# A transformer block's kernel: EPS as a third triple of the moments' merger, a factor folded into the gated product, and a new order of steps

## The chip, the cores and the metric

The kernel runs on all 8 cores of one Trainium2 chip; each core computes 4 of the 32 sequences (items) and no core waits for another. The time is device microseconds of the slowest core, the median of several runs. All times below are microseconds unless marked otherwise.

## The reference, cut to what matters

x is [32, 128, 128] (items, tokens, features), the context has the same shape, heads are 16 of 8 features. Three residual stages follow one another, each on a layernorm of x:

```python
def _layernorm(x, eps=1e-05):
    m = jnp.mean(x, axis=-1, keepdims=True); v = jnp.var(x, axis=-1, keepdims=True)
    return (x - m) / jnp.sqrt(v + eps)
# act_quant: s = 127 / clip(max|x|, 1e-5); round(x*s) / s          per token
# weight_quant: s = 1 / clip(mean|w|, 1e-5); clip(round(w*s), -1, 1) / s
# bitlinear(x, w) = act_quant(x) @ weight_quant(w).T
x = x + self_attention(_layernorm(x))           # its own layernorm with gamma and beta, window of 32 keys, residual inside
x = x + cross_attention(_layernorm(x), ctx, ctx)  # 16 heads, no projections
def ffn(x):
    g = bitlinear(x, w_gate); u = bitlinear(x, w_up)      # 128 -> 512
    h = jnp.square(jax.nn.relu(g)) * u
    return bitlinear(h, w_down)                           # 512 -> 128
x = x + ffn(_layernorm(x))
```

## The kernel before, in words

**Tiling.** An item is one 128x128 tile, tokens on partitions. A core has items 0 to 3 (`B` = 4). Item 0 is a group of its own in the opening, items 1 to 3 are the second group, so that `z.0`, `zT.0`, `xn.0`, `kp.0`, `qp.0` work on item 0 and `z.1` to `qp.1` on the three others together. The eight PSUM banks are named `p10`, `p11`, `p20`, `p21` (scores), `pv`, `a`, `b`, `c`; a semaphore `filled` and one `taken` per bank keep PE and its readers apart.

**Order.** `ORDER_TEXT` is one list of all steps, `step.item` or `step.item.part`. Each engine's block calls `run`, which goes through the list and carries out the steps for which that engine has a function, so the list fixes the order on each engine's queue and nothing else; what one engine needs of another it awaits by a semaphore inside the step. A step that is moved in the list changes only its place among the steps of its own engine. The ordinal of every fill of a bank (`nth`) is computed from the list too.

**The steps of an item.** Opening: `sstats` (DVE L969 on: moments and two variances), `spow` (POOL, power -1/2), `z` (DVE, normalised x), `zT` (PE transposition), `xn` (ACT, with gamma and beta), `kp`, `qp`, `v` (PE projections), `kc`, `qc`, `vtake` (ACT copies), `km` (keys masked by heads; DVE for item 0, POOL L417 for the others). `hmask` makes the head mask on DVE. `const`, `aconst` and `fill` make constants and fill buffers; `aconst.0.1` (ACT L527) is four copies of the window's mask, which `s1m` (PE L677) writes into the score banks as two 512-column products. `sbase` (POOL) is the residual's base. `warm` (PE L814) is a product of zeros that nothing reads.

Self attention: `s1m`, `s1` (PE L698, 32 small products an item), `smax` (DVE L1000), `sneg` (PE L709, subtracts the maxima in the bank), `sexp` (ACT), `sT` (PE), `stake` (ACT), `spv` (PE L731), `snorm` (DVE), `sOn`, `sonT`, `sP` (PE, ACT, PE), `x1` (DVE L1028, x after the stage).

Cross attention: `xstats` (DVE, `moments`), `xpow` (POOL L447), `xq` (DVE, normalised), then `xhi`, `xrest`, `xmid`, `xlow` split q into three bf16 parts in slots (ACT and POOL by turns), `qT` (PE L872), `qtake.g` and `qtake.g.1` (ACT L584, two halves), `c1` (PE L750, scores for the maxima), `cmax` (DVE L1007, four an item), `c2`, `cneg` (PE L763, L771), `cexp` (ACT L600), `cpv` (PE L793), `ctake`, `cOT`, `cnorm`, `x2` (POOL; DVE for item 3). The keys are split in the same way on POOL: `ctx.0` to `ctx.0.3` (L424 to L430) make parts 1, 2 and 3, and `kstack` on SP's queue (L326) sends them to their slots by 6, 4 and 2 transfers of 64 KB. The first `c1` waits for all twelve (`k_stacked`). `ctx.0.4` fills the values, `wsum`, `wcross`, `wmean` give the weights' means, and `wround.0` to `wround.0.8` (POOL L466 to L471) round the three weights in three stages each; the down product needs all nine.

Feed-forward: `fstats` (DVE, `moments`), `centre` (POOL L504; DVE for item 3), `fpow` (POOL L476, L478), `fmax`, `great`, `inv`, `shift` (DVE), `fprod` (POOL, three small products that give the item's factor f, `f_small[:, g, 5:6]`), `xqT`, `xqtake`, `gate`, `relu`, `square`, `up`, `gated` (DVE L1091), `hmax` (L1096), `hgreat` (L1104), `hinv` (L1109), `hfac` (L1113), `hshift` (ACT L629; DVE L1120 for item 3), `hT` (PE L906), `htake` (ACT L634), `dn` (PE L915), `y` (DVE L1126), `store` (SP).

The gate and up weights are rounded to -1, 0, 1 and x is an integer in the product, so the hidden values lack one factor per token, f; `hgreat` multiplies the maximum by f, and `hfac` gives 127 f / (the greatest) as the scale of `hshift`.

## Time and profile before

| | |
|---|---|
| median of 3 runs | 65.19 (65.18 to 65.22) |
| profiled execution: its time | 65.03 |
| its span on the slowest core (cores 62.6 to 63.3) | 63.3 |
| PE busy, 934 products | 54.7 (86%) |
| DVE busy, 145 instructions | 44.9 (71%) |
| ACT busy, 95 | 43.2 (68%) |
| POOL busy, 87 | 37.2 (59%) |

The span is from the first to the last instruction of the core; the execution's time has 1.7 more around it. A timeline row gives the start, the duration of a merged group, engine, line, operation, what it writes and reads, how many instructions, and in brackets how long the engine had been idle and which engine's work ended the wait. A group of several instructions that follow closely is one row, so its duration is the sum of the starts' distances and of the last one's length.

### The profile page before, as it was taken

To read this page: it belongs to the slowest core of one execution; us is meant where nothing else is said; L and a number is where in the kernel's file an instruction comes from. 1 tells how busy PE (TensorE), PEld (TensorE's weight loads), DVE (VectorE), ACT (ScalarE), POOL (GpSimd) and SP (SyncE) were. 2 spreads that over 40 slices of the span, in tenths; PEclk is the share of its full clock that TensorE was granted. 3 is DMA by queue.
4 is the path that set the end of the run, shared out by engine and by line. 5 is a ranking of instruction groups with operands and counts; after the bars stand their busy time and mean duration, and the time that the engine had idled before them with its cause. 6 is when DMAs were issued, how large, how long until landed. Compare 5 with 4: busy or idle time off the path is not lost.

```text
span 63.3 us, 2324 instructions; the slowest of 8 cores (62.6 to 63.3 us)
## 1 busy us (share of the span) xinstructions
PE 54.7 (86%) x934; PEld 33.8 (53%) x939; DVE 44.9 (71%) x145; ACT 43.2 (68%) x95; POOL 37.2 (59%) x87
## 2 busy tenths in 40 slices
PE   2999989999999999996999999999979876768920
PEld 0314534663655764865787778778755421236510
DVE  3440869805723943975999799878999999999540
ACT  5642305693751967996799599699698376999620
POOL 4677079977999876251346345567498848830000
PEclk9999999999999999999999999999999999999999
DMA  0649871035500036510000000000000000000121
GB/s 0 169 136 261 275 277 43 19 98 77 61 14 0 10 99 78 67 16 0 10 0 0 16 0 0 10 0 0 0 0 10 0 0 0 0 0 0 41 83 41
DMA packets 2314, 3.02 MB, mean 48 GB/s; under 512 B 256, under 2 KB 1920, under 8 KB 2304
## 3 DMA queue, kind: packets, MB, share of 16 engines
q1 hardware_dynamic: 2304, 2.89, 19.4%
q8 instruction: 7, 0.11, 0.8%
q14 instruction: 3, 0.02, 0.2%
HBM read 1.84 MB, written 0.26 MB: 33 GB/s over the span
## 4 chain that ended last, share of the span: by engine, by line
PE 59%; DVE 15%; ACT 10%; POOL 6%; issue 6%; POOLq 0%
PE bank_p L698 8%; PE bank_p L719 5%; PE bank_pv L793 4%; PE bank_b L731 4%; DVE c_neg L1007 4%; PE bank_pv L814 4%; PE bank_p L771 4%; PE bank_p L750 3%; PE bank_p L677 3%; PE bank_p L709 3%; PE bank_c L844 2%; PE bank_b L832 2%; PE bank_a L872 2%; ACT hidden L629 2%; PE bank_b L862 2%
## 5 line engine op out<-in xcount | busy, mean ns | idle before, releaser
L1007 DVE TENSOR_REDUCE c_neg<-bank_p 128x4 bf16<-128x512 f32 x16 | 10.4, 683 | 0.8 <-PE bank_p L750 0.6
L814 PE MATMUL bank_pv<-zeros 128*128 128x512 bf16 x25 | 9.2, 449 | 1.5 <-DVE strip L931 1.2
L600 ACT ACTIVATE c_exp<-bank_p 128x512 f32<-128x512 f32 x16 | 8.9, 598 | 2.0 <-PE bank_p L771 1.9
L1000 DVE TENSOR_REDUCE s_neg<-bank_p 128x8 bf16<-128x512 f32 x8 | 5.2, 686 | 4.3 <-PE bank_p L698 4.3
L589 ACT ACTIVATE s_exp<-bank_p 128x512 f32<-128x512 f32 x8 | 4.7, 604 | 2.7 <-PE bank_p L709 2.6
L698 PE MATMUL bank_p<-s_km,s_q 32*32 32x256 f32 x128 | 5.3, 386 | 0.5
L771 PE MATMUL bank_p<-ident_b,c_neg 128*128 128x128 bf16 x64 | 5.5, 220 | 0.1
L814 PEld LDWEIGHTS bank_pv<-zeros 128*128 128x128 bf16 x29 | 3.0, 111 | 3.7 <-issue 1.5
L793 PE MATMUL bank_pv<-c_exp,c_v 128*18 128x128 f32 x128 | 4.6, 275 | 0.0
L719 PE MATMUL bank_p<-ident,s_exp 128*128 128x128 f32 x32 | 4.6, 276 | 0.0
L584 ACT COPY c_q<-bank_a 128x512 bf16<-128x512 bf16 x8 | 4.5, 597 | 0.0
L594 ACT COPY s_pT<-bank_p 128x512 f32<-128x512 f32 x8 | 4.4, 595 | 0.1
L771 PEld LDWEIGHTS bank_p<-ident_b,c_neg 128*128 128x128 bf16 x64 | 3.8, 98 | 1.1 <-DVE c_neg L1007 0.3
L451 POOL TENSOR_TENSOR c_qrest<-c_qn,c_qslots 128x128 f32<-128x128 f32 x4 | 1.7, 427 | 4.2 <-ACT c_qslots L567 4.2
L719 PEld LDWEIGHTS bank_p<-ident,s_exp 128*128 128x128 f32 x32 | 3.7, 141 | 0.8 <-issue 0.6
L447 POOL TENSOR_TENSOR c_rstd<-c_var,minus_half 128x1 f32<-128x1 f32 x4 | 2.2, 558 | 3.1 <-DVE c_var L967 3.1
L750 PE MATMUL bank_p<-c_k,c_q 48*128 48x128 bf16 x64 | 3.3, 218 | 0.7 <-issue 0.7
L559 ACT COPY s_v<-bank_c 64x192 f32<-64x192 f32 x8 | 2.6, 330 | 1.7 <-PE bank_c L844 1.6
L763 PE MATMUL bank_p<-c_q,c_k 48*128 48x128 bf16 x64 | 3.2, 218 | 0.4 <-ACT c_exp L600 0.4
L793 PEld LDWEIGHTS bank_pv<-c_exp,c_v 128*18 128x18 f32 x128 | 3.0, 97 | 0.8 <-ACT c_exp L600 0.2
L417 POOL TENSOR_TENSOR s_km<-s_k,head_mask 128x512 f32<-128x512 f32 x3 | 3.1, 1038 | 0.3 <-ACT s_k L549 0.3
L389 POOL TENSOR_TENSOR s_rstd<-s_var,minus_half 128x1 f32<-128x1 f32 (+1 forms) x2 | 1.4, 706 | 3.0 <-DVE s_var L982 3.0
(146 smaller groups left out, 138.8 us busy)
## 6 DMA issues: line engine op xcount, KB each, us to landing
w<-in_w_second SPq DMA_DIRECT2D x1, 832.0 KB, 7.1
c_k<-c_kparts SPq DMA_DIRECT2D x12, 64.0 KB
c_kT<-in_ctx_t SPq DMA_DIRECT2D x1, 256.0 KB, 4.3
c_kn<-in_ctx_k SPq DMA_DIRECT2D x1, 256.0 KB, 7.3
out<-y_out SPq DMA_DIRECT2D x4, 64.0 KB, 1.6
w<-in_w_first SPq DMA_DIRECT2D x1, 193.0 KB, 2.5
x_in<-in_x SPq DMA_DIRECT2D x1, 192.0 KB, 3.7
x_in<-in_x SPq DMA_DIRECT2D x1, 64.0 KB, 1.9
```

The source lines that it names most:

```text
L584: nc.scalar.copy(c_q[:, g, i * n:(i + 1) * n, :], view[:, i * n:(i + 1) * n, :])\
L589: nc.scalar.activation(s_exp[:, g, i, :], bank[f"p1{i}"][:], ACT.Exp, scale=SCALE)\
L594: nc.scalar.copy(s_pT[:, g, i, :], bank[f"p2{i}"][:]).then_inc(taken[f"p2{i}"], 1)
L600: nc.scalar.activation(c_exp[:, g % 2, i, :], bank[name][:], ACT.Exp, scale=SCALE)\
L698: last = mm(columns[block_(b)], s_q[group(r), g * S + b * WINDOW:g * S + (b + 1) * WINDOW], s_km[group(r), g, :, first_key(b):first_key(b) ...
L719: last = tr(bank[f"p2{i}"][:, at], s_exp[:, g, i, at], ident[:])
L750: last = mm(bank[f"p1{odd}"][:, j * S:(j + 1) * S], c_q[half(h), g, h // 2, :], c_k[half(h), h // 2, g * S:(g + 1) * S], start=True, stop= ...
L771: last = mm(bank[name][:, j * S:(j + 1) * S], c_neg[:, g, n:n + 1].to_broadcast([128, S]), ident_b[:], start=False, stop=True, skip_group_ ...
L793: last = mm(bank["pv"][VC * j:VC * j + PAIR, two * S:(two + 1) * S], c_v[:, g].rearrange("p h c -> p (h c)")[:, first:first + PAIR], cross ...
L814: mm(bank["pv"][:], zeros[:, 0:128], zeros[:], start=True, stop=True, skip_group_check=True)
L1000: V.tensor_reduce(s_neg[:, g, i * 2 * HPC:(i + 1) * 2 * HPC], bank[name][:].rearrange("p (j k) -> p j k", k=NEAR), AX.X, ALU.max, negate=T ...
L1007: V.tensor_reduce(c_neg[:, g, i * HPC:(i + 1) * HPC], bank[name][:].rearrange("p (j k) -> p j k", j=HPC), AX.X, ALU.max, negate=True).then ...
```

## The change

- `moments` no longer adds EPS to the variance in a third DVE instruction. The statistics of a token are now nine numbers, `bn[:, 0 or 1, g, 0:9]`: two triples (count, mean, count times variance) from the statistics instruction and a third, set once to (0, 0, 128 EPS), so that the merger's variance has EPS in it. It goes for the moments of the cross attention and of the feed-forward (8 instructions). Two fills on POOL, in `fill.0.3`, set the third triple; the first `xstats` waits for them.
- The item's factor f enters the gated product: `gated` becomes a three-operand instruction, (hidden times f) times up, and so waits for `fprod`. `hgreat` multiplies by 1/127 in place of f, with one constant changed in `wmean`, and `hfac` is gone (4 instructions). `hshift` waits for `hinv` and takes its result.
- The list of steps is another one. Nothing else differs: the number of matmuls, of warm ones too (29), of ACT instructions and of transfers is the same.

What the new list moves on each engine, against the old one:

- **PE**: `s1m.0` behind `qp.0`, one warm product more ahead of `zT.0`; `zT.1` ahead of three warm products and both `sneg` of item 0; `sT.0.1` between `kp.1` and `qp.1`, `sT.0` behind `qp.1` (`sT.0` stood ahead of both, `sT.0.1` behind); `spv.0`, `spv.0.1` and a warm product ahead of `v.1`; `sT.1` and `wcross` ahead of `s1m.2`, `v.2` behind `sT.1.1`; `sT.2` ahead of `s1.3`; `sP.1`, `sneg.3` and `qT.0` ahead of `sneg.3.1`; `sT.3` ahead of `c1.0` (it was `sT.3.1`). In the tail `gate.1` and `up.1` ahead of the warm products, `hT.0` behind `up.3`, and the warm product between `dn.1` and `hT.3` behind `hT.3`.
- **DVE**: `hmask` ahead of `sstats.0`; `sstats.1` ahead of `km.0`; the maxima of a pair swapped in several places; `wmean` behind `snorm.0`; `xstats.3` ahead of `cmax.1.2`; `xq.2` between `cmax.0.2` and `cmax.0.3`; `gated.0` ahead of `inv.1`; `hgreat.0` ahead of `cnorm.3`, `hinv.0` ahead of `centre.3`; `gated.3` ahead of `hinv.2`; `y.0` ahead of `hinv.3`.
- **ACT**: `xn.0` ahead of `aconst.0.1`; `xn.1` ahead of `vtake.0` and of both exponentials of item 0 (it stood between these two); `sexp.1`, `sexp.1.1` ahead of `vtake.1`; `stake.2` ahead of `xmid.0`; `qtake.0` ahead of the second exponential of item 3; `sonT.3` ahead of `cexp.0.3`; `hshift.0` ahead of `relu.2`.
- **POOL**: `fill.0.3` from the first place to behind `fill.0.4`; `spow.0` ahead of `const.0.2`; `ctx.0`, `ctx.0.1`, `ctx.0.2` one behind another ahead of `sbase.0.2` and `km.1` (the last two of them stood behind `km.2` and `km.3`); `fill.0.5` behind `km.1`; the `wround` steps from `.3` on earlier (`wround.0.7` ahead of `centre.0`), the last one behind `fprod.3`; `fprod.0` ahead of `x2.1`.
- **SP**: the same order.

```diff
+BN = 6 + 3
@@ ORDER_TEXT @@
-fill.0.3 warm.0 sstats.0 warm.0.1 warm.0.2 warm.0.3 const.0 aconst.0 const.0.1 const.0.2 warm.0.4 warm.0.5
-aconst.0.1 hmask.0 spow.0 fill.0.4 s1m.0 sbase.0 z.0 zT.0 xn.0 warm.0.6 kp.0 km.0 qp.0 v.0 qc.0 s1.0 s1.0.1 sstats.1
-warm.0.7 fill.0.5 smax.0 warm.0.8 spow.1 z.1 warm.0.9 warm.0.10 warm.0.11 sbase.0.1 sneg.0 vtake.0 sbase.0.2 ctx.0
-smax.0.1 warm.0.12 sbase.1 sbase.1.1 sexp.0 zT.1 xn.1 warm.0.13 sneg.0.1 sT.0 kp.1 sexp.0.1 qp.1 kc.1 wsum.0 sT.0.1
-vtake.0.1 qc.1 s1m.1 wcross.0 stake.0 wmean.0 km.1 s1.1 kstack.0 s1.1.1 wround.0 v.1 fill.0.1 km.2 spv.0 stake.0.1
...
+warm.0 const.0 warm.0.1 warm.0.2 const.0.1 warm.0.3 hmask.0 sstats.0 warm.0.4 warm.0.5 spow.0 z.0 warm.0.6 zT.0
+aconst.0 warm.0.7 xn.0 sstats.1 kp.0 km.0 const.0.2 sbase.0 qp.0 aconst.0.1 fill.0.4 s1m.0 qc.0 fill.0.3 v.0 s1.0
+spow.1 s1.0.1 warm.0.8 z.1 zT.1 warm.0.9 xn.1 sbase.0.1 smax.0.1 warm.0.10 smax.0 warm.0.11 sneg.0.1 sneg.0 vtake.0
+kp.1 sexp.0.1 sT.0.1 ctx.0 sexp.0 qp.1 kc.1 sT.0 vtake.0.1 ctx.0.1 ctx.0.2 s1m.1 sbase.0.2 qc.1 stake.0 km.1 s1.1
+wsum.0 stake.0.1 s1.1.1 spv.0 spv.0.1 smax.1 smax.1.1 kstack.0 warm.0.12 sneg.1 sbase.1 v.1 fill.0.1 sneg.1.1 sexp.1
...
-x2.3 up.1 shift.2 fstats.3 warm.3.2 xqT.2 centre.3 hgreat.0 fmax.3 relu.1 square.1 warm.3.3 warm.3.4 fpow.3 xqtake.2
-gated.1 warm.3.5 great.3 hinv.0 inv.3 hfac.0 gate.2 wround.0.7 shift.3 wround.0.8 relu.2 up.2 square.2 hmax.1 xqT.3
-warm.3.6 gated.2 hgreat.1 xqtake.3 hmax.2 gate.3 hinv.1 fprod.2 hshift.0 hgreat.2 hT.0 relu.3 up.3 hfac.1 square.3
-hinv.2 warm.3.7 htake.0 gated.3 hfac.2 fprod.3 hmax.3 dn.0 hgreat.3 hshift.1 hshift.2 hinv.3 hT.1 hT.2 y.0 warm.3.8
-hfac.3 htake.1 htake.2 dn.1 hshift.3 warm.3.9 store.0 y.1 hT.3 dn.2 store.1 y.2 htake.3 dn.3 y.3 store.2 store.3
...
+fstats.3 warm.3 relu.1 xqT.2 hinv.0 warm.3.1 square.1 centre.3 fmax.3 warm.3.2 fpow.3 gated.1 xqtake.2 warm.3.3
+fprod.2 great.3 inv.3 shift.3 gate.2 hshift.0 warm.3.4 up.2 hmax.1 fprod.3 warm.3.5 relu.2 square.2 gated.2 hgreat.1
+wround.0.8 xqT.3 xqtake.3 gate.3 relu.3 hmax.2 up.3 hinv.1 hT.0 square.3 htake.0 warm.3.6 hgreat.2 hshift.1 gated.3
+hinv.2 hshift.2 dn.0 warm.3.7 hT.1 htake.1 hmax.3 hgreat.3 hT.2 y.0 dn.1 hinv.3 htake.2 hshift.3 y.1 hT.3 warm.3.8
+htake.3 dn.2 warm.3.9 y.2 store.0 dn.3 y.3 store.1 store.2 store.3
@@ -220,9 +223,9 @@
         s_onT = sb("s_onT", [128, B, S])
 
         x1 = sb("x1", [128, B, D])
-        c_bn = sb("c_bn", [128, B, 6])
+        bn = sb("bn", [128, 2, B, BN])
+        c_bn, f_bn = bn[:, 0], bn[:, 1]
         c_mv = sb("c_mv", [128, B, 2])
-        c_var = sb("c_var", [128, B, 1])
         c_rstd = sb("c_rstd", [128, B, 1])
         c_qn = sb("c_qn", [128, B, D])
         c_kT = sb("c_kT", [128, B * S])
@@ -241,9 +244,7 @@
         c_o = sb("c_o", [128, B, D])
 
         x2 = sb("x2", [128, B, D])
-        f_bn = sb("f_bn", [128, B, 6])
         f_mv = sb("f_mv", [128, B, 2])
-        f_var = sb("f_var", [128, B, 1])
         f_rstd = sb("f_rstd", [128, B, 1])
         f_small = sb("f_small", [128, B, 8])
         xc = sb("xc", [128, B, D])
@@ -261,7 +262,7 @@
         consts_set, table_in = sem("consts_set"), sem("table_in")
         head_mask_set, unseen_set, ident_b_set = sem("head_mask_set"), sem("unseen_set"), sem("ident_b_set")
         sv_set, cv_set, slots_zero, ones_set = sem("sv_set"), sem("cv_set"), sem("slots_zero"), sem("ones_set")
-        sv_ones = sem("sv_ones")
+        sv_ones, bn_tail = sem("sv_ones"), sem("bn_tail")
         w_summed, w_meaned, w_rounded = sem("w_summed"), sem("w_meaned"), sem("w_rounded")
         zeros_set = sem("zeros_set")
         s_stats, s_powed, z_ready = sem("s_stats"), sem("s_powed"), sem("z_ready")
@@ -279,12 +280,11 @@
         f_great, f_factor = sem("f_great"), sem("f_factor")
         f_shifted, f_scaled = sem("f_shifted"), sem("f_scaled")
         h_squared, h_maxed, h_great, h_inverse = sem("h_squared"), sem("h_maxed"), sem("h_great"), sem("h_inverse")
-        h_factor = sem("h_factor")
         h_shifted, last_h_shifted = sem("h_shifted"), sem("last_h_shifted")
         written = sem("written")
 
 
-        N_CSTATS, N_FSTATS, N_FPOWS, N_FSCALED = 3, 3, 2, 3
+        N_CSTATS, N_FSTATS, N_FPOWS, N_FSCALED = 2, 2, 2, 3
         W_MEANS, W_STAGES = 5, 3
 
         def items_of(p):
@@ -377,6 +377,8 @@
                              0.0).then_inc(slots_zero, 1)
                 elif i == 3:
                     G.memset(ones[:], 1.0).then_inc(ones_set, 1)
+                    G.memset(bn[:].rearrange("p t b c -> p (t b) c")[:, :, 6:8], 0.0).then_inc(bn_tail, 1)
+                    G.memset(bn[:].rearrange("p t b c -> p (t b) c")[:, :, 8:9], D * EPS).then_inc(bn_tail, 1)
                 else:
 
                     items = slice(0, 1) if i == 4 else slice(1, B)
@@ -444,7 +446,7 @@
 
             def xstats(g, i):
                 pool.wait_ge(c_stats, N_CSTATS * (g + 1))
-                G.tensor_tensor(c_rstd[:, g, :], c_var[:, g, :], minus_half[:, 0:1], ALU.pow).then_inc(c_powed, 1)
+                G.tensor_tensor(c_rstd[:, g, :], c_mv[:, g, 1:2], minus_half[:, 0:1], ALU.pow).then_inc(c_powed, 1)
 
             def xsplit(g, i):
                 pool.wait_ge(c_hi, g + 1)
@@ -473,9 +475,9 @@
             def fpow(g, i):
 
                 pool.wait_ge(f_stats, N_FSTATS * (g + 1))
-                G.tensor_tensor(f_rstd[:, g, :], f_var[:, g, :], minus_half[:, 0:1], ALU.pow).then_inc(f_powed, 1)
+                G.tensor_tensor(f_rstd[:, g, :], f_mv[:, g, 1:2], minus_half[:, 0:1], ALU.pow).then_inc(f_powed, 1)
                 pool.wait_ge(f_powed, N_FPOWS * g + 1)
-                G.tensor_scalar(f_small[:, g, 2:3], f_var[:, g, :], f_rstd[:, g, :], EPS, ALU.mult, ALU.mult)\
+                G.tensor_scalar(f_small[:, g, 2:3], f_mv[:, g, 1:2], f_rstd[:, g, :], EPS, ALU.mult, ALU.mult)\
                     .then_inc(f_powed, 1)
 
             def fq(g, i):
@@ -625,9 +627,9 @@
             def h_shift(g, i):
                 if g == LAST:
                     return
-                act.wait_ge(h_factor, g + 1)
+                act.wait_ge(h_inverse, g + 1)
                 nc.scalar.activation(hidden[:, g, :], hidden[:, g, :], ACT.Identity, bias=ROUND,
-                                     scale=h_small[:, g, 3:4]).then_inc(h_shifted, 1)
+                                     scale=h_small[:, g, 2:3]).then_inc(h_shifted, 1)
 
             def h_turn(g, i):
                 act.wait_ge(filled[bank_of("hT", g)], nth(bank_of("hT", g), "hT", 0, g) + 1)
@@ -955,16 +957,14 @@
                 V.tensor_scalar(wc[:, 1:2], wmean[:, 2:3], 1.0 / 127.0, None, ALU.mult).then_inc(w_meaned, 1)
                 dve.wait_ge(w_meaned, 3)
                 V.tensor_scalar(wc[:, 3:4], wc[:, 1:2], EPS, None, ALU.mult).then_inc(w_meaned, 1)
-                V.tensor_scalar(wc[:, 2:3], wc[:, 0:1], wmean[:, 1:2], wc[:, 1:2], ALU.mult, ALU.mult)\
+                V.tensor_scalar(wc[:, 2:3], wc[:, 0:1], wmean[:, 1:2], wmean[:, 2:3], ALU.mult, ALU.mult)\
                     .then_inc(w_meaned, 1)
 
-            def moments(g, src, bn, mv, var, signal, n):
-
-                V.bn_stats(bn[:, g, :], src[:, g, :]).then_inc(signal, 1)
-                dve.wait_ge(signal, n * g + 1)
-                V.bn_aggr(mv[:, g, :], bn[:, g, :]).then_inc(signal, 1)
-                dve.wait_ge(signal, n * g + 2)
-                V.tensor_scalar(var[:, g, :], mv[:, g, 1:2], EPS, None, ALU.add).then_inc(signal, 1)
+            def moments(g, src, stats, mv, signal):
+
+                V.bn_stats(stats[:, g, 0:6], src[:, g, :]).then_inc(signal, 1)
+                dve.wait_ge(signal, 2 * g + 1)
+                V.bn_aggr(mv[:, g, :], stats[:, g, :]).then_inc(signal, 1)
 
             def sstats(p, i):
                 items, before = items_of(p), stats_before(p)
@@ -1029,7 +1029,9 @@
 
             def xstats(g, i):
                 dve.wait_ge(taken["b"], nth("b", "sP", 0, g) + 1)
-                moments(g, x1, c_bn, c_mv, c_var, c_stats, N_CSTATS)
+                if g == 0:
+                    dve.wait_ge(bn_tail, 2)
+                moments(g, x1, c_bn, c_mv, c_stats)
 
             def normalise_x1(g, i):
                 dve.wait_ge(c_powed, g + 1)
@@ -1050,7 +1052,7 @@
                     dve.wait_ge(last_summed, 1)
                 else:
                     dve.wait_ge(c_summed, g + 1)
-                moments(g, x2, f_bn, f_mv, f_var, f_stats, N_FSTATS)
+                moments(g, x2, f_bn, f_mv, f_stats)
 
             def centre(g, i):
                 if g != LAST:
@@ -1088,7 +1090,9 @@
 
                 dve.wait_ge(h_squared, g + 1)
                 dve.wait_ge(filled[bank_of("up", g)], nth(bank_of("up", g), "up", 0, g) + 1)
-                V.tensor_tensor(hidden[:, g, :], hidden[:, g, :], bank[bank_of("up", g)][:], ALU.mult)\
+                dve.wait_ge(f_scaled, N_FSCALED * (g + 1))
+                V.scalar_tensor_tensor(out=hidden[:, g, :], in0=hidden[:, g, :], scalar=f_small[:, g, 5:6],
+                                       in1=bank[bank_of("up", g)][:], op0=ALU.mult, op1=ALU.mult)\
                     .then_inc(taken[bank_of("up", g)], 1)
 
             def h_max(g, i):
@@ -1100,24 +1104,18 @@
 
 
                 dve.wait_ge(h_maxed, g + 1)
-                dve.wait_ge(f_scaled, N_FSCALED * (g + 1))
-                V.tensor_scalar(h_small[:, g, 1:2], h_small[:, g, 0:1], f_small[:, g, 5:6], wc[:, 3:4],
+                V.tensor_scalar(h_small[:, g, 1:2], h_small[:, g, 0:1], 1.0 / 127.0, wc[:, 3:4],
                                 ALU.mult, ALU.max).then_inc(h_great, 1)
 
             def h_inverted(g, i):
                 dve.wait_ge(h_great, g + 1)
                 V.reciprocal(h_small[:, g, 2:3], h_small[:, g, 1:2]).then_inc(h_inverse, 1)
 
-            def h_factored(g, i):
-                dve.wait_ge(h_inverse, g + 1)
-                V.tensor_scalar(h_small[:, g, 3:4], h_small[:, g, 2:3], f_small[:, g, 5:6], 127.0, ALU.mult, ALU.mult)\
-                    .then_inc(h_factor, 1)
-
             def h_shift(g, i):
                 if g != LAST:
                     return
-                dve.wait_ge(h_factor, g + 1)
-                V.tensor_scalar(hidden[:, g, :], hidden[:, g, :], h_small[:, g, 3:4], ROUND, ALU.mult, ALU.add)\
+                dve.wait_ge(h_inverse, g + 1)
+                V.tensor_scalar(hidden[:, g, :], hidden[:, g, :], h_small[:, g, 2:3], ROUND, ALU.mult, ALU.add)\
                     .then_inc(last_h_shifted, 1)
 
             def y_sum(g, i):
@@ -1132,7 +1130,7 @@
                  "smax": near_maxima, "cmax": maxima, "snorm": snorm, "x1": sadd, "xstats": xstats, "xq": normalise_x1,
                  "cnorm": cnorm, "x2": x2_sum, "fstats": fstats, "centre": centre, "fmax": f_max, "great": great,
                  "inv": inverse, "shift": shift, "gated": gated, "hmax": h_max,
-                 "hgreat": h_greatest, "hinv": h_inverted, "hfac": h_factored, "hshift": h_shift, "y": y_sum})
+                 "hgreat": h_greatest, "hinv": h_inverted, "hshift": h_shift, "y": y_sum})
 
 
 def kernel(x, ctx_1024, L0_attn_gamma, L0_attn_beta, L0_attn_W_qkv, L0_attn_W_out, L0_ffn_w_gate, L0_ffn_w_up,
```

## Rows read from the trace of the kernel before

**Rows 1.** The page: the span, and the chain that ended last by engine

```profile
span 63.3 us, 2324 instructions; the slowest of 8 cores (62.6 to 63.3 us)
...
PE 59%; DVE 15%; ACT 10%; POOL 6%; issue 6%; POOLq 0%
```

**Rows 2.** Timeline from 0 to 16 (start us, us, engine, line; what ended the idle before)

```profile
1.69 0.42 SPq L335 DMA_DIRECT2D x_in<-in_x  x1
...
2.94 1.04 ACT L527 COPY unseen<-strip 32x64 bf16<-32x64 bf16 x4 [0.47 <-POOL strip L348]
...
4.03 1.04 PE L677 MATMUL bank_p<-unseen,ident_b 128*128 128x512 bf16 x2
...
5.32 0.46 ACT L535 ACTIVATE xnT<-bank_a,w 128x128 f32<-128x128 f32 x1 [1.34 <-PE bank_a L822]
...
6.53 0.69 DVE L995 TENSOR_TENSOR s_km<-bank_b,head_mask 128x512 f32<-128x512 f32 x1 [2.01 <-PE bank_b L832]
...
6.65 0.57 PE L844 MATMUL bank_c<-w,xnT 128*64 128x64 f32 x12
...
7.14 0.67 DVE L973 BATCH_NORM_STATS2 s_bn<-x_in 128x6 f32<-128x128 f32 x3
...
7.28 1.45 PE L698 MATMUL bank_p<-s_km,s_q 32*32 32x256 f32 x32
...
8.38 0.86 POOL L389 TENSOR_TENSOR s_rstd<-s_var,minus_half 128x3 f32<-128x3 f32 x1 [2.41 <-DVE s_var L982]
...
9.38 0.85 DVE L987 TENSOR_SCALAR z<-x_in,s_mv,s_rstd 128x128 f32<-128x128 f32 x3
...
10.29 0.55 PE L822 MATMUL bank_a<-ident,z 128*128 128x128 f32 x3
...
13.43 0.59 PE L677 MATMUL bank_p<-unseen,ident_b 128*128 128x512 bf16 x2
...
14.20 1.45 PE L698 MATMUL bank_p<-s_km,s_q 32*32 32x256 f32 x32
```

**Rows 3.** Timeline: the keys' transfers, the first cross scores

```profile
20.76 3.87 SPq L326 DMA_DIRECT2D c_k<-c_kparts  x6
...
29.02 0.25 PEld L750 LDWEIGHTS bank_p<-c_k,c_q 48*128 48x128 bf16 x8 [0.90 <-ACT c_q L584]
```

**Rows 4.** Timeline of DVE: mergers of statistics and what follows them

```profile
7.73 0.30 DVE L976 BATCH_NORM_AGGREGATE s_mv<-s_bn 128x2 f32<-128x6 f32 x3
...
45.46 0.18 DVE L965 BATCH_NORM_AGGREGATE f_mv<-f_bn 128x2 f32<-128x6 f32 x1
...
45.75 0.25 DVE L1016 RECIPROCAL c_rs<-bank_b 128x16 f32<-128x16 f32 x1
```

**Rows 5.** Timeline from 41 to 45: POOL's chain and DVE's wait for it

```profile
41.56 0.40 POOL L504 TENSOR_TENSOR xc<-x,f_mv 128x128 f32<-128x128 f32 x1 [0.40 <-DVE f_mv L965]
...
42.88 0.21 DVE L1074 TENSOR_SCALAR f_small<-f_small 128x1 f32<-128x1 f32 x1 [0.41 <-POOL f_small L478]
...
44.28 0.61 POOL L471 TENSOR_SCALAR wq<-w 128x512 bf16<-128x512 f32 x1
```

**Rows 6.** Timeline from 54 to 59: the tail

```profile
54.41 0.71 ACT L629 ACTIVATE hidden<-hidden,h_small 128x512 f32<-128x512 f32 x1
...
58.41 0.21 DVE L1113 TENSOR_SCALAR h_small<-h_small,f_small 128x1 f32<-128x1 f32 x1
```

**Rows 7.** DMA issues by line: KB each, median us to landing

```profile
x_in<-in_x SPq DMA_DIRECT2D x1, 192.0 KB, 3.7
```

**Rows 8.** Stretches: the transfers' data (last columns: DMA share, GB/s)

```profile
27.50:28.00 0.50, 0.50 (x34) 0.47 (x24) 0.18 (x2) 0.50 (x2) 0.41 (x1) 1.00 0.00 0
```

**Rows 9.** Timeline of DVE: a two-operand and a three-operand form from PSUM

```profile
26.48 0.29 DVE L1028 TENSOR_TENSOR x<-bank_b,base 128x128 f32<-128x128 f32 x1
...
58.14 0.35 DVE L1126 SCALAR_TENSOR_TENSOR y_out<-bank_c,h_small,x 128x128 f32<-128x128 f32 x1
```

**Rows 10.** Stretches: PE busy, then POOL and granted clock, from 4 to 5

```profile
4.00:5.00 1.00, 0.97 (x3) 0.45 (x4) 0.41 (x1) 0.00 (x0) 1.00 (x4) 1.00 0.20 54
```

34 lines of the change are left out of this document (17 added, 17 removed).

## The prediction

> **What bounds the kernel now.** I read the page first: the chain that ended last is 59% PE, 15% DVE and 10% ACT [rows 1], so no engine alone sets the time; PE sets the order of work and waits at a few places for the others. I then read the timeline from the start, looking for those places. The first is the opening: until the masked keys of items 1 to 3 are there, PE fills its queue with warm matmuls, and the scores of item 1 start only at 14.20 [rows 2]. The second is the start of the cross attention: PE stands idle before its first scores, whose weights load at 29.02 after an idle 0.90 [rows 3]. The third is the stretch from 41 to 54, in which DVE is busy nearly throughout, with short chains to POOL and back [rows 4, 5]. The last is the end of item 3, a plain chain over PE, ACT and DVE [rows 6]. About 0.2% of the time, 0.13 us, is what a measurement of this kernel can tell from no change.
>
> **The opening, step by step.** The new order puts the statistics of items 1 to 3 ahead of the masked keys of item 0 on DVE. Their x was issued at 1.69 [rows 2] and lands 3.7 later [rows 7], at 5.4. The statistics last from 7.14 to about 8.3, when POOL's power starts [rows 2]: 1.16. So they run from 5.45 to 6.6, the masked keys (0.69) follow to 7.3, as late as before (7.22), and the power (0.86) runs from 6.7 to 7.55. The normalised x, three instructions of 0.85 together as now, can follow at 7.6 and be done at 8.45; it was done at 10.2.
> Against that, the four copies that make the mask (1.04) now lie behind the copy of the first transposed x on ACT, which ends at 5.78 and gains 0.1 or so: 5.7 to 6.7. PE's mask matmuls, moved behind the projections of q and k, start at 6.75. They issue over some 0.45, the values' projections over 0.5 (they take 0.57 at 6.65), and item 0's scores start at 7.7 instead of 7.28: 0.4 lost. The scores end at 9.2, and the transposition of items 1 to 3 follows at 9.4 instead of 10.29: 0.9 won. It isn't kept whole. Between the projection of k and item 1's mask PE now does both transpositions of item 0's exponentials where it did one (0.45 more, four products), and ACT both exponentials ahead of the copy of k. I get the copy of k and POOL's masked keys behind it some 0.4 earlier, and so item 1's scores at 13.8 instead of 14.20 [rows 2]. **Gain here: 0.4.**
> From there to 24 much of this goes. Ahead of item 2's scores PE now also does one transposition of item 1 (0.45), a warm matmul (0.2) and the weights' sum (0.15), and less of the values of item 2 (0.5). The scores, maxima and exponentials of an item are a latency chain of their own. By adding them up I get item 2 some 0.1 to 0.2 earlier and the split of q for item 0 at 24.0, 0.1 earlier. **Left: 0.1.**
>
> **The keys' transfers.** The last six of the twelve transfers that stack the key parts are issued from 20.76 on and occupy the queue for 3.87, to 24.63; no data moves after 27.5 [rows 8], and the first cross scores load at 29.02, 0.9 after the last ACT work that they need [rows 3]. What they then lack is not in the row; a transfer's completion, 1.5 after its last data, is the one thing left that they wait for.
> The change moves the two steps that split the second part directly behind the first, at some 8.7 to 10.4, in POOL's idle time, so that four of those six issues go out behind the first six, by 15.4. Two are left, behind the third part (some 21.9): with 0.65 each they are out by 23.2, 1.4 sooner, and with the same 4.4 from the last issue to use they are there at 27.6. Then PE is next late: its own queue and the ACT copy of q. That copy is moved ahead of one exponential (0.5), and the transposition of the other half ahead of the scores costs nothing new; I place the scores at 28.2, 0.85 sooner. On the way to the first cross exponential a wait for the maxima of that pair takes back a quarter. **Shift there, all in: 0.6**, between 0.1 (ACT, nearly full from 24 on, binds) and 0.9.
>
> **Cross stage.** Each moments triple loses its third instruction. The merger starts at 45.46 and, with the addition between them, the next independent instruction at 45.75 [rows 4]. Three mergers in a row take 0.30, a tenth each [rows 4], so without the addition the next could start at some 45.56: 0.19 each, eight times. It counts only where DVE ends last: that is so between 41 and 52, and of the four that stand there I count two, 0.4. The merger reads nine numbers for six; between nothing and half its 0.18 again (0.09), I take 0.01, by the tenth per start. The two new fills are at most 0.2 on POOL at about 6 us, ahead of a wait to 6.7, which hides them; without that cover they would delay the power by as much.
> POOL pays: a rounding step of 0.61 moves into the 0.40 of idle ahead of the centring at 41.56 [rows 5], so centring, power and the factor that DVE already awaited 0.41 at 42.88 come 0.2 to 0.3 later against the rest. The three products of the factor now lie ahead of the next sum of x2, 1.0 long, but that sum has such a margin. Saved 0.4, lost 0.3, and 0.2 more of the shift waits behind PE: **I carry 0.5** to item 3's last normalisation.
>
> **Gated product and tail.** The product becomes a three-operand form. That form takes 0.35 at 128 columns from PSUM, the two-operand form 0.29 [rows 9]: 0.06 more if it is a fixed part, 0.24 if it grows with 512 columns. I take 0.06, since both stream the same columns; two of the four lie on the path, 0.12. It also waits for the factor of POOL; by POOL's order this is ready half a microsecond or more ahead in all four, as the last rounding moves behind it, and the last down product has the cover of a hidden turned and copied. The factor times 127 (0.21 at 58.41 [rows 6]) goes, four times, and with the first two small steps of item 0 moved ahead DVE's stretch before the last shift is shorter by about 0.3. ACT's shift of item 0 (at 54.41, between the last copy of x and item 3's relu [rows 6]) moves ahead of item 2's relu; item 3's relu, which followed it, still waits for its own matmul, so by itself this gives nothing. The last transposition still stands behind item 1's down product on PE, which hides most of what the shorter chain at 58.41 gives. **Tail: 0.3 won, less 0.1: 0.2.**
>
> **Sum.** 0.5 + 0.2 = 0.7. The profiled execution was 65.03 for a span of 63.3 [rows 1], so it would be 64.3; the median of the runs, 65.19, stands 0.16 above it, and on its scale I forecast 64.5.
>
> **Rivals.**
> Further shift: the keys' 0.9 is kept whole and all four last additions count (0.8). Then 1.3 is won: 63.9. For it: DVE is the last to end in most of that stretch. Against: POOL's later factor.
> Nothing left: ACT, with hardly a gap from 24 to 31, binds, so only 0.1 of the keys' gain survives, and the tail's 0.2 is eaten by the three-operand form at its upper bound and by POOL: 65.1, no change. For it: DVE, ACT and PE are all near full there. Against: the idle 0.90 there [rows 3] is idle of PE ahead of work that the rest follows.
> Slower, by the clock at the start: the mask pair takes 1.04 at 4.03 and 0.59 at 13.43 [rows 2], so PE runs at the lower of its two levels (1.2 for 2.4 GHz) at first, though the records grant 1.00 and show it busy for 0.97 of the microsecond from 4 to 5 [rows 10], warm matmuls and the mask pair back to back. Now the mask pair is gone from there, PE stands idle for about half a microsecond ahead of the first transposition, and for more ahead of the mask. If the higher level comes only after item 0's scores, the mask and the values ahead of them last twice as long (0.45 and 0.5 more) and the following transposition and projections 0.45 more: 1.4 lost less the 0.7, so 65.9. The Trainium skill (TensorE: Matmul & The Clock Gate, What's actually happening) says that the slow state is the default and that activity releases it, which speaks against this change. It decides the sign from half of that on, 0.7. Against it: the gap is short and the warm matmuls stay.
> That DVE's edits bring nothing since they are hidden is in the first two.
>
> **Chances.** Forecast (64.1 to 64.9) 0.53, further shift 0.18, nothing left 0.15, slower clock 0.14. Faster by over 0.2% is the first two and a little of the third, 0.73; within it 0.11; slower 0.16. The range leaves out the worse half of the clock's case and the best tenth: 63.6 to 65.5.
>
> **What would show it.** The first cross scores at 28.2 or earlier with no idle ahead of them; item 1's scores at 13.8 and item 0's near 7.7; the start of cross exponentials near 31.2; no gap of DVE over 0.5 ahead of the factor at 42.3; gated products of 0.74. Wrong would be: matmuls of the opening still twice as long at 8, an idle PE ahead of the cross scores, or DVE waiting for POOL's factor in a gated product.

## The result, and the profile after

The changed kernel takes 67.39 (median of four runs, 66.81 to 69.72) against 65.2 before (65.18, 65.19, 65.22 and one of 68.25): a ratio of 1.031, with a 95% interval of 1.019 to 1.042. I had forecast 64.5 and a range up to 65.5. The ratios in this text leave a kernel's long executions out, and the kernel before has them too: in 31 of its 49 executions beside the experiments one or two cores come 3 late (medians of its three lots 67.95, 65.41 and 68.02, of all 67.94; best 64.98). So 67.39 is 2.2 above an execution of the kernel before in which every core is on time, but not above its median over all 49. What four executions do say is that none of them came near the forecast, and why is in their cores. So I count cores as well as runs.

The profiled execution took 69.72. Of its page, the span, the granted clock in 40 slices and the chain by engine:

```profile
span 68.0 us, 2310 instructions; the slowest of 8 cores (62.1 to 68.0 us)
...
PEclk9999999999999955999999999999999999999999
...
PE 70%; ACT 9%; DMA 6%; DVE 5%; issue 5%; SPq 1%; ACTq 0%
```

PE has 70% of the chain, where it had 59% [rows 1], and two slices show half the clock. But the cores differ, as they hardly did before (62.6 to 63.3). Span and mean granted clock of each core after:

```profile
core 0: 62.6 us, clock 1.000
core 1: 62.1 us, clock 1.000
core 2: 62.7 us, clock 1.000
core 3: 63.5 us, clock 0.999
core 4: 68.0 us, clock 0.975
core 5: 65.3 us, clock 0.999
core 6: 64.4 us, clock 1.000
core 7: 63.7 us, clock 1.000
```

Cores 0 to 2 are half a microsecond *faster* than before's typical 63.1, and core 1 a whole one. The slowest of eight sets the time, and that is core 4. The opening on its PE (timeline):

```profile
4.53 0.47 PE L824 MATMUL bank_a<-ident,z 128*128 128x128 f32 x1
4.79 0.63 PE L816 MATMUL bank_pv<-zeros 128*128 128x512 bf16 x1
5.71 0.80 PE L834 MATMUL bank_b<-xnT,w 128*128 128x128 f32 x2 [0.28 <-ACT xnT L537]
...
6.73 1.06 PE L679 MATMUL bank_p<-unseen,ident_b 128*128 128x512 bf16 x2
7.72 0.91 PE L846 MATMUL bank_c<-w,xnT 128*64 128x64 f32 x12
8.56 2.34 PE L700 MATMUL bank_p<-s_km,s_q 32*32 32x256 f32 x32
11.23 0.85 PE L824 MATMUL bank_a<-ident,z 128*128 128x128 f32 x3 [0.33 <-issue]
```

And the same of core 1 in the same execution:

```profile
5.58 0.49 PE L834 MATMUL bank_b<-xnT,w 128*128 128x128 f32 x2 [0.20 <-ACT xnT L537]
...
6.51 0.61 PE L679 MATMUL bank_p<-unseen,ident_b 128*128 128x512 bf16 x2 [0.22 <-ACT unseen L529]
7.05 0.57 PE L846 MATMUL bank_c<-w,xnT 128*64 128x64 f32 x12
7.55 1.45 PE L700 MATMUL bank_p<-s_km,s_q 32*32 32x256 f32 x32
...
9.16 0.49 PE L824 MATMUL bank_a<-ident,z 128*128 128x128 f32 x3
```

Same instructions, the same order, 1.6 times the duration: on core 4 item 0's scores take 2.34 instead of 1.45, and the transposition of items 1 to 3 starts 2.1 later. The mask pair at 6.73 takes 1.06, as it took 1.04 at 4.03 before, where the clock had not risen [rows 2]. Read off such lengths and the first entry of the granted clock, the clock rose between 4.1 and 6.3 on all eight cores before; after, it rose by 5.9 on cores 0 to 3 and at about 5.5 on core 6, but at 9.5 on core 7 and at 14 on cores 4 and 5. (On core 6 only the lengths tell.) A core's own gaps don't say whether it will be one of them: core 5, which rose at 14, had PE idle for 0.19 ahead of the first transposition and 0.16 behind it, core 1, which rose in time, for 0.15 and 0.20.

Core 4 then lost the clock again. The row of PE just before, and its stretches (PE, PEld, DVE, ACT, POOL busy; granted clock; DMA share; GB/s):

```profile
22.71 0.40 PE L700 MATMUL bank_p<-s_km,s_q 32*32 32x256 f32 x1 [0.93 <-issue]
```

```profile
22.00:24.00 2.00, 1.29 (x19) 0.53 (x20) 0.00 (x0) 0.59 (x2) 2.00 (x2) 1.00 0.03 8
24.00:26.00 2.00, 2.00 (x17) 1.49 (x18) 1.29 (x2) 1.00 (x3) 0.06 (x1) 0.52 0.13 33
26.00:28.00 2.00, 2.00 (x49) 1.28 (x49) 0.78 (x3) 1.27 (x4) 0.37 (x1) 0.62 0.12 33
```

After a stretch with PE idle for 0.7 of 2.0 it grants about half, from 24.1 to 27.5. The idle time stands in the middle of item 2's scores, and the profile shows nothing that PE waits for. Cores 3 and 6 have the same gap (0.96 and 0.70) and kept their clock; cores 0, 1, 2, 5 and 7 don't have it. Its cause stays open; cores 3 and 6 have spans of 63.5 and 64.4, where cores 0 to 2 have 62.1 to 62.7.

So there are two faults of the clock: a rise that comes late (I call a core **late** when its span is 65 or more with a mean clock above 0.98) and a **fall** afterwards (mean clock 0.98 or less). This is a label by span. In the profiled executions the lengths of the products bear it out for each core that has it (core 5 here, two cores of kernel 3, two of kernel 4, one of kernel 6); in the others it is an inference. In the four executions 8 of 32 cores were late and 3 had fallen. By the Trainium skill (TensorE: Matmul & The Clock Gate, What's actually happening) the low state is the default, which activity releases, and the number of slow matmuls varies between runs of one kernel. The traces agree and add that it varies between the cores of one execution: the same instructions take 1.45 on core 1 and 2.34 on core 4.

Where the clock did rise in time, the forecast can be read step by step. Core 1, first before and then after:

```profile
28.83 0.26 PEld L750 LDWEIGHTS bank_p<-c_k,c_q 48*128 48x128 bf16 x8 [0.77 <-ACT c_q L584]
```

```profile
28.04 0.22 PEld L752 LDWEIGHTS bank_p<-c_k,c_q 48*128 48x128 bf16 x8 [0.17 <-issue]
...
42.10 0.21 DVE L1076 TENSOR_SCALAR f_small<-f_small 128x1 f32<-128x1 f32 x1 [0.60 <-POOL f_small L480]
...
44.49 0.20 DVE L967 BATCH_NORM_AGGREGATE f_mv<-bn 128x2 f32<-128x9 f32 x1
...
44.70 0.26 DVE L1016 RECIPROCAL c_rs<-bank_b 128x16 f32<-128x16 f32 x1
...
51.45 0.74 DVE L1094 SCALAR_TENSOR_TENSOR hidden<-hidden,f_small,bank_c 128x512 f32<-128x512 f32 x1
```

The cross scores load at 28.04 for 28.83, with 0.17 ahead of them instead of 0.77. Core 1 is the best case: on cores 0 and 2, on time too, they load at 28.62 and 28.65 for 28.87 and 28.89. DVE awaits POOL's factor for 0.60 instead of 0.41 [rows 5]. The merger over nine numbers takes 0.20 for 0.18, and the next instruction follows 0.21 after its start instead of 0.29 [rows 4]. The gated product takes 0.74; the two-operand form took 0.67 to 0.69 before.

### The profile page after: what moved, and what is told of

It reads as the page before. It is cut to its first block, busy times and chain, and to the rows that moved or that the text cites. A ratio compares the mean times of both kernels' runs of the same rounds, so it can differ in the third digit from the quotient of the medians.

```text
span 68.0 us, 2310 instructions; the slowest of 8 cores (62.1 to 68.0 us)
## 1 busy us (share of the span) xinstructions
PE 59.2 (87%) x933; PEld 36.1 (53%) x939; DVE 43.7 (64%) x133; ACT 43.2 (64%) x95; POOL 37.1 (55%) x89
## 4 chain that ended last, share of the span: by engine, by line
PE 70%; ACT 9%; DMA 6%; DVE 5%; issue 5%; SPq 1%; ACTq 0%
PE bank_p L700 10%; PE bank_p L721 6%; DMA w<-in_w_first 6%; PE bank_p L773 5%; PE bank_pv L795 5%; PE bank_pv L816 4%; PE bank_c L846 4%; PE bank_p L711 4%; PE bank_p L752 3%; PE bank_p L679 3%; PE bank_b L733 3%; ACT c_exp L602 3%; PE bank_p L765 3%; PE bank_a L874 3%; PE bank_b L834 2%
## 5 line engine op out<-in xcount | busy, mean ns | idle before, releaser
L816 PE MATMUL bank_pv<-zeros 128*128 128x512 bf16 x25 | 10.1, 490 | 1.2 <-DVE strip L933 1.2
L700 PE MATMUL bank_p<-s_km,s_q 32*32 32x256 f32 x128 | 6.6, 447 | 1.3 <-issue 0.9
L537 ACT ACTIVATE xnT<-bank_a,w 128x128 f32<-128x128 f32 (+1 forms) x2 | 1.1, 564 | 7.6 <-PE bank_a L824 4.9
L721 PE MATMUL bank_p<-ident,s_exp 128*128 128x128 f32 x32 | 5.3, 290 | 0.1
L449 POOL TENSOR_TENSOR c_rstd<-c_mv,minus_half 128x1 f32<-128x1 f32 x4 | 2.2, 560 | 5.2 <-DVE c_mv L967 5.2
L700 PEld LDWEIGHTS bank_p<-s_km,s_q 32*32 32x32 f32 x128 | 1.6, 111 | 4.7 <-PE bank_p L700 2.2
L711 PE MATMUL bank_p<-s_neg,ident_b 128*128 128x512 bf16 x8 | 3.7, 490 | 0.2 <-DVE s_neg L1000 0.2
L846 PEld LDWEIGHTS bank_c<-w,xnT 128*64 128x64 f32 x48 | 2.5, 194 | 2.1 <-issue 1.4
```

What stands on the lines that cost most here:

```text
L700: last = mm(columns[block_(b)], s_q[group(r), g * S + b * WINDOW:g * S + (b + 1) * WINDOW], s_km[group(r), g, :, first_key(b):first_key(b) ...
L711: mm(bank[f"p1{i}"][:], ident_b[:], s_neg[:, g, i * 2 * HPC:(i + 1) * 2 * HPC].unsqueeze(2).to_broadcast([128, 2 * HPC, NEAR]), start=Fals ...
L721: last = tr(bank[f"p2{i}"][:, at], s_exp[:, g, i, at], ident[:])
L816: mm(bank["pv"][:], zeros[:, 0:128], zeros[:], start=True, stop=True, skip_group_check=True)
L846: last = mm(bank["c"][odd * HALF:(odd + 1) * HALF, w * HALF:(w + 1) * HALF], tokens, by_half[:, odd], start=True, stop=True, skip_group_ch ...
```

## The experiments

My theory after the result: the moved mask pair (two 512-column products, 1.04 at the lower level) was what kept PE at work until the clock rose; without it some core misses the rise. Rivals: the new arithmetic, the new steps behind the opening, or a disturbance that has nothing to do with the kernel. The last two columns count cores over all executions of a kernel. The kernel before has late cores as well, so the question is how many: 0.25 of the cores after, 0.11 before.

| kernel | runs: median (lowest to highest) | late | fallen |
|---|---|---|---|
| after | 4: 67.39 (66.81 to 69.72) | 8 of 32 | 3 |
| before, beside the experiments | 49: 67.95; 65.41; 68.02 (best 64.98) | 43 of 392 | 1 |
| 1 after, mask back | 12: 67.6 (64.8 to 69.08) | 1 of 96 | 29 |
| 2 after, more warm products | 8: 66.33 (64.66 to 69.36) | 0 of 64 | 7 |
| 3 before, mask moved | 4: 68.11 (67.94 to 69.28) | 9 of 32 | 1 |
| 4 before, new arithmetic | 7: 68.48 (65.53 to 68.72) | 8 of 56 | 0 |
| 5 as 1, gap filled | 6: 66.42 (65.85 to 70.01) | 0 of 48 | 6 |
| 6 before, keys early | 6: 67.45 (64.44 to 68.64) | 5 of 48 | 0 |
| 7 before, one more warm product | 12: 65.36 (64.98 to 68.46) | 1 of 96 | 0 |
| 8 as 1, statistics back | 7: 68.57 (66.98 to 70.22) | 0 of 56 | 30 |
| 9 joined | 6: 64.89 (64.57 to 65.04) | 0 of 48 | 0 |
| 10 joined, old arithmetic | 6: 65.66 (65.41 to 66.38) | 0 of 48 | 0 |
| 11 before with 6 and 7 | 6: 65.04 (64.67 to 65.5) | 0 of 48 | 0 |
| 12 as 8, more warm products | 6: 68.15 (66.41 to 69.29) | 8 of 48 | 8 |

**1. The mask back in its place.** All of the change, but the mask pair ahead of item 0's transposition again (with its making, `const.0.2` and `aconst.0.1`, earlier as well, and `warm.0.7` behind `zT.1`).

```diff
-hmask.0 sstats.0 warm.0.4 warm.0.5 spow.0 z.0 warm.0.6 zT.0 aconst.0 warm.0.7 xn.0
-km.0 const.0.2 sbase.0 qp.0 aconst.0.1 fill.0.4 s1m.0 qc.0
+hmask.0 sstats.0 warm.0.4 warm.0.5 const.0.2 spow.0 z.0 s1m.0 zT.0 warm.0.6 aconst.0 aconst.0.1 xn.0
+km.0 sbase.0 qp.0 fill.0.4 qc.0
```

> The changed kernel with one thing undone: the window mask's making on POOL and ACT and its two 512-column products on PE stand where they stood before, ahead of the first transposition, and one warm product is moved behind the transposition of items 1 to 3. Theory A (the change lets PE's clock stay at the lower level on some cores, because the two mask products no longer follow the warm ones): all eight cores reach the higher level by 6.5, as before, no core's span is over 63, and the time is 64.2 to 64.7, 0.990 of before. Rival B (the new order is slower by itself, in the self attention or the cross stage, and the clock at the start is a side show): the time stays above 66. Rival C (the slow runs are the chip's own disturbance of that hour): the time is like the changed kernel's fastest run of the same hour, 66.8.

Late cores go from 8 of 32 to 1 of 96, and the best execution, with all eight spans between 61.6 and 63.1, takes 64.80: some of the gain is there once the rise is. But it is one execution of twelve; 29 cores fell later, at mean clocks of 0.945 to 0.974, and the ratio, from the two shortest executions, is 0.999 (0.990 to 1.008). The edit cures the first fault and leaves the second. In that best execution, which is the profiled one, no core fell; its core 4 ahead of item 0's scores:

```profile
7.78 1.45 PE L700 MATMUL bank_p<-s_km,s_q 32*32 32x256 f32 x32 [1.07 <-DVE s_km L995]
```

PE stands for 1.07 because the masked keys of item 0 now wait behind the statistics of items 1 to 3, whose x landed late: the statistics started at 5.96 on this core, after DVE had waited 1.40 for it.

**2. More warm products in the changed kernel.** The mask stays where the change put it.

```diff
-zT.0 aconst.0 warm.0.7 xn.0
+zT.0 aconst.0 warm.0.7 warm.0.19 xn.0
-qp.0 aconst.0.1 fill.0.4 s1m.0
+qp.0 warm.0.20 warm.0.21 aconst.0.1 fill.0.4 s1m.0
```

> The changed kernel with three more warm products and nothing else: one between the first transposition and the projection of k, two behind the projection of q, ahead of the mask. They do no work that anything reads. Theory A: PE has no gap of over 0.2 between 1.2 and 7, most or all cores reach the higher level by 7, and the time is 64.3 to 65.0, although PE has more to do. If one or two cores still come late in some executions, the time scatters between 64.5 and 67. Rival B: more work on PE ahead of the projections makes it slower still, 67.5 or more. Rival C: no difference from the changed kernel, 66.8 to 67.5.

None of 64 cores was late: it isn't the mask pair as such, but work of PE in that place. Two of eight executions are free of both faults and short, 64.66 and 64.73, and the ratio of 0.992 (0.990 to 0.995) is theirs alone. Seven cores fell, and the median of 66.33 is well above what I expected.

**3. The mask pair moved in the kernel before**, with two of its warm products drawn forward, one to each side of the transposition.

```diff
-aconst.0.1 hmask.0 spow.0 fill.0.4 s1m.0 sbase.0 z.0 zT.0 xn.0 warm.0.6 kp.0 km.0 qp.0 v.0
+aconst.0.1 hmask.0 spow.0 fill.0.4 sbase.0 z.0 warm.0.6 zT.0 warm.0.7 xn.0 kp.0 km.0 qp.0 s1m.0 v.0
```

> The kernel before with one thing of the change: the two mask products moved behind the projection of q on PE, one warm product in their place and one behind the first transposition; the making of the mask stays where it was. Theory A: it has the changed kernel's fault in full. Some cores still run the scores of item 0 at the lower level (2.3 for the 32 products, against 1.45), their spans are 2 to 3 longer, and the time is 66.5 to 68.5. Rival B (the fault lies in the rest of the new order): the time is 65.2 to 65.5, and all cores are at the higher level by 6.5.

Of 32 cores 9 are late, as in the changed kernel (8 of 32); of the kernel before in the same lot it was 17 of 160. All four executions have a late core, so the ratio of 1.043 (1.040 to 1.047) sets executions with one against executions of the kernel before without; against the median of all its executions in that lot, 67.95, kernel 3's 68.11 is no different. Three cores of its profile, and core 1's opening:

```profile
core 1: 66.3 us, clock 1.000
core 2: 63.6 us, clock 1.000
core 3: 63.3 us, clock 0.992
```

```profile
4.75 0.47 PE L822 MATMUL bank_a<-ident,z 128*128 128x128 f32 x1 [0.35 <-DVE z L987]
...
6.79 1.06 PE L677 MATMUL bank_p<-unseen,ident_b 128*128 128x512 bf16 x2
7.79 0.91 PE L844 MATMUL bank_c<-w,xnT 128*64 128x64 f32 x12
8.62 2.34 PE L698 MATMUL bank_p<-s_km,s_q 32*32 32x256 f32 x32
```

This one move on PE makes late cores more frequent, without any other part of the change. The price is here too: 66.3 against 63.3, so **3.0 for a core that misses the rise**, and the clock of core 1 came at 13.7. Note that its mean clock reads 1.000: the records begin with the rise, so only the lengths (2.34 for 1.45) tell of it.

**4. The arithmetic alone**, in the order of before (`hfac` dropped from the list, everything else as it was).

```diff
-N_CSTATS, N_FSTATS, N_FPOWS, N_FSCALED = 3, 3, 2, 3
+N_CSTATS, N_FSTATS, N_FPOWS, N_FSCALED = 2, 2, 2, 3
...
-V.tensor_tensor(hidden[:, g, :], hidden[:, g, :], bank[bank_of("up", g)][:], ALU.mult)\
+dve.wait_ge(f_scaled, N_FSCALED * (g + 1))
+V.scalar_tensor_tensor(out=hidden[:, g, :], in0=hidden[:, g, :], scalar=f_small[:, g, 5:6],
+                       in1=bank[bank_of("up", g)][:], op0=ALU.mult, op1=ALU.mult)\
```

> The changed kernel's arithmetic (EPS as a third triple, the factor in the gated product, no factor step) in the order of before. Theory A: the arithmetic is worth what the sum says of DVE alone, 0.3 to 0.5, so 64.7 to 64.9, and the clock of all cores rises as before. Rival B (the three-operand product or the wait for POOL's factor costs more than the saved steps): 65.3 or more. Rival D (all of it is hidden in this order, which was laid out for the longer steps): 65.1 to 65.25.

The median core takes 63.8 against 63.1 before, and the best execution 65.53 against 65.19: in the old order the arithmetic loses 0.3 to 0.7. (The ratio, 1.013, has an interval of 1.000 to 1.026, from three executions.) I had expected a gain of 0.3 to 0.5. DVE on core 1:

```profile
55.00 0.75 DVE L1094 SCALAR_TENSOR_TENSOR hidden<-hidden,f_small,bank_c 128x512 f32<-128x512 f32 x1 [0.97 <-POOL f_small L493]
```

Item 2's gated product waits 0.97 for the factor, whose three products stand behind the last rounding (`wround.0.8`) on POOL in the old list. That is the wait for which I had looked in the new order and which its POOL order avoids.

**5. The gap of kernel 1 filled** with three warm products between the values and item 0's scores.

```diff
-fill.0.3 v.0 s1.0
+fill.0.3 v.0 warm.0.19 warm.0.20 warm.0.21 s1.0
```

> The kernel with the mask put back, with three warm products more, between the values' projections of item 0 and its first scores, where PE stood idle for 0.5 to 1.6. Theory A (in the kernel with the mask put back the clock falls again on some cores because PE stands idle right after it rose, and the long executions come from that): hardly a core has a mean granted clock of 0.975 or less (it was some 3 in 10 of them), and most executions lie between 64.2 and 64.9. Rival B (the fall comes from another stretch of the new order, further back): as many cores as before have 0.975 or less, and the median stays at 67 to 68. Rival C (the warm products delay the scores and nothing else): fast executions of 65.0 to 65.3.

The falls went from 29 of 96 cores to 6 of 48, so the gap seems to count, but they did not end. One is in the profile: core 5 stood idle for 1.05 ahead of item 0's scores, which still wait for x, and its clock fell at 10.7. Nor is the clock all: three executions without a late or fallen core took 65.85 to 66.22, their slowest cores 64.1 to 64.5, and the ratio is 1.015 (1.010 to 1.019). What these cores lost was not looked into.

**6. The keys' steps alone moved** in the kernel before.

```diff
-km.1 s1.1 kstack.0
+km.1 ctx.0.1 ctx.0.2 s1.1 kstack.0
...
-sneg.2 ctx.0.1 smax.2.1 km.3 x1.0 vtake.2.1 ctx.0.2 sneg.2.1
+sneg.2 smax.2.1 km.3 x1.0 vtake.2.1 sneg.2.1
```

> The kernel before with one part of the change alone: the two POOL steps that make the second part of the keys stand right behind item 1's masked keys, so that four of the last six transfers go out earlier. Theory A (the first cross scores wait for the transfers): the idle of 0.7 ahead of the first cross scores goes, and the fast executions come down by 0.3 to 0.6, to 64.6 to 64.9. Rival B (something else holds the first cross scores): the idle stays within 0.1 and the time is 65.1 to 65.3. Rival C (POOL's masked keys for item 2 come late by the moved steps): an idle of PE ahead of item 2's scores, and 65.3 or more.

One execution was free of late cores: 64.44, 0.75 under 65.19, with cores at 62.1 to 62.7. It is a single one; over all executions the median core takes 62.7 against 63.1. Five others had one late core each (67.4 to 68.6). In the profile the idle time ahead of the first cross scores is gone on all eight cores; core 2:

```profile
27.91 0.23 PEld L750 LDWEIGHTS bank_p<-c_k,c_q 48*128 48x128 bf16 x8 [0.17 <-ACT c_q L584]
```

**7. One warm product more** in the kernel before, behind item 0's transposition.

```diff
-zT.0 xn.0 warm.0.6 kp.0
+zT.0 xn.0 warm.0.6 warm.0.19 kp.0
```

> The kernel before with one warm product more, between the first transposition and the projection of k, which closes PE's gap of 0.13 at 5.7 and pads the short transposition. Theory A (whether a core is late to the higher level hangs on what PE does between 4 and 6): the executions of 68 that the kernel before shows here (14 of 20) become rarer, at most 4 in 10, and the fast ones are 65.2 to 65.5. Rival B (the late cores have nothing to do with PE's work, but with the chip): as many executions of 68 as the kernel before in the same hour. Rival C: the extra product delays the projections on every core, 65.5 or more in the fast executions.

One execution of 12 is above 66.5, where before has 8 of 18 beside it; 1 core of 96 is late. The kernel before stood near the edge itself, and against its executions without late cores the product costs nothing that shows (1.002, 0.999 to 1.005).

**8. Kernel 1 with the statistics of items 1 to 3 behind item 0's masked keys again.**

```diff
-xn.0 sstats.1 kp.0 km.0 sbase.0
+xn.0 kp.0 km.0 sstats.1 sbase.0
```

> The kernel with the mask put back, with the statistics of items 1 to 3 behind the masked keys of item 0 on DVE again, as before. Theory A: item 0's scores follow the values' projections without a gap, so the clock doesn't fall again and there are few cores at 0.975 or less; but the transposition of items 1 to 3 comes later by 0.5 or more and fast executions are 64.6 to 65.2. Rival B (another stretch lets the clock fall): as many long executions as with the mask put back alone. If my price for the earlier statistics is right, fast executions are 0.2 to 0.4 above those with the mask put back (64.8).

This should have taken the gap away. It moved it: 30 of 56 cores fell, in every execution at least three, and the ratio is 1.072 (1.065 to 1.078). Core 4, PE and its stretches, and core 0's transposition:

```profile
6.72 1.45 PE L700 MATMUL bank_p<-s_km,s_q 32*32 32x256 f32 x32
8.10 0.10 PEld L816 LDWEIGHTS bank_pv<-zeros 128*128 128x128 bf16 x1 [0.41 <-issue]
11.08 0.90 PE L824 MATMUL bank_a<-ident,z 128*128 128x128 f32 x3 [2.91 <-DVE z L987]
```

```profile
8.00:10.00 2.00, 0.17 (x8) 0.10 (x1) 1.29 (x3) 0.00 (x0) 1.92 (x5) 1.00 0.61 204
10.00:12.00 2.00, 0.92 (x4) 0.79 (x5) 2.00 (x3) 0.00 (x0) 1.91 (x3) 0.78 0.18 47
12.00:14.00 2.00, 2.00 (x6) 0.70 (x5) 1.88 (x2) 0.87 (x2) 0.08 (x1) 0.50 0.50 85
```

```profile
10.30 0.55 PE L824 MATMUL bank_a<-ident,z 128*128 128x128 f32 x3 [1.60 <-DVE z L987]
```

The transposition of items 1 to 3 has fewer warm products ahead of it than before's list puts there (1 for 6), so PE stands idle, on core 4 for some 2.5 (the row says 2.91, but the record of the one warm product, whose weights load at 8.10, is missing; on core 0 it takes 0.39). Just then the clock falls to half, from 11.1 to 14.5. The length of the idle time alone doesn't decide it, though: cores 1 and 3 fell after 1.52 and 1.47, and cores 0, 5, 6 and 7 stood for 1.59 to 1.60 and kept their clock.

**9. Joined.** The order of before up to item 1's scores, with one more warm product, and then the order and arithmetic of the change with the two keys' steps behind those scores.

```diff
-fill.0.4 s1m.0 sbase.0 z.0 zT.0 xn.0 warm.0.6 kp.0
+fill.0.4 s1m.0 sbase.0 z.0 zT.0 xn.0 warm.0.6 warm.0.19 kp.0
...
-km.1 s1.1 kstack.0 s1.1.1 wround.0
+km.1 s1.1 ctx.0.1 ctx.0.2 stake.0.1 s1.1.1 spv.0 spv.0.1 smax.1 smax.1.1 kstack.0
```

> The order of before up to item 1's scores, with one warm product more behind the first transposition, and from there the order and the arithmetic of the changed kernel; the second part of the keys is made behind item 1's masked keys. Theory A (all that was wrong with the change is its opening): the clock rises and stays up as in the kernel before with one warm product more, executions of 67 and more are at most 2 in 10, and the fast ones are 64.1 to 64.6: the gain of the early keys (0.75) and 0.1 to 0.4 of the cross stage and tail. Rival B (the later part of the new order or the arithmetic costs): 64.7 or more, worse than the early keys alone (64.44).

**The lowest median of all: 64.89**, all six executions between 64.57 and 65.04, no core late or fallen. Before has 65.08 as its best and 68.02 as its median beside it (too few of its executions there are free of late cores for an interval). Against its executions with every core on time (65.08 and 65.22 there, 65.19 at first) that is 0.2 to 0.3. I had expected 64.1 to 64.6, and 64.89 lies where my rival had it, by which the later part of the change costs something; the mark for that was kernel 6's 64.44, a single execution. Core 1, one of the last to rise:

```profile
4.11 1.04 PE L679 MATMUL bank_p<-unseen,ident_b 128*128 128x512 bf16 x2
4.95 0.47 PE L824 MATMUL bank_a<-ident,z 128*128 128x128 f32 x1
5.22 1.06 PE L816 MATMUL bank_pv<-zeros 128*128 128x512 bf16 x2
...
7.03 0.57 PE L846 MATMUL bank_c<-w,xnT 128*64 128x64 f32 x12
7.56 1.45 PE L700 MATMUL bank_p<-s_km,s_q 32*32 32x256 f32 x32
```

The pair at 4.11 is still at the lower level; PE goes on without a gap, and the values at 7.03 are at the higher one. Its span is 63.1.

**10. Joined, with the arithmetic of before** (three instructions in `moments`, the two-operand product, `hfac` behind `hinv`).

```diff
-xqT.2 hinv.0 warm.3.1
+xqT.2 hinv.0 hfac.0 warm.3.1
```

> The same joined order with the arithmetic of before (EPS added by an own instruction, the factor in the greatest and in the scale, the factor step behind each inverse). Theory A (the new arithmetic is worth its place in the new order): 0.2 to 0.5 more than the joined kernel. Rival B (it is hidden or eaten by the three-operand product, 0.75 for 0.68): within 0.1 of it.

65.66 against 64.89, and the shortest execution of kernel 10, 65.41, is longer than the longest of kernel 9, 65.04: in this order the new arithmetic gains 0.77. The same pair shows what the order does without it: 65.66 is some 0.5 above the 65.19 of the kernel before, though the keys come early in it. The order alone loses and the arithmetic alone loses (kernel 4); together they gain.

**11. The kernel before with the edits of 6 and 7.**

> The kernel before with two small edits: the second part of the keys made behind item 1's masked keys, and one warm product more behind the first transposition. Theory A: the gain of the one and the steadiness of the other add up: fast executions of 64.4 to 64.7 and at most 2 in 10 of 67 or more. Rival B (the product's gain in steadiness was chance): as many long ones as the kernel before in the same hour.

65.04, none late, against my 64.4 to 64.7: three executions took 64.67, three 65.40 to 65.50, and why they part stays open. Its median core takes 62.8 against 63.1, as in kernel 9. Two small edits of the list come within 0.15 of kernel 9.

**12. Kernel 8 with six warm products behind item 0's scores.**

```diff
-s1.0 spow.1 s1.0.1 warm.0.8
+s1.0 spow.1 s1.0.1 warm.0.19 warm.0.20 warm.0.21 warm.0.22 warm.0.23 warm.0.24 warm.0.8
```

> The kernel with the mask put back and the statistics back behind item 0's masked keys, in which the clock fell at 10 to 11 on many cores, with six warm products more behind item 0's scores, where PE stood idle for 2.9. Theory A (the clock falls because PE is idle there): hardly a core at 0.975 or less, most executions within 64.4 to 65.2. Rival B (the clock falls because of the many small products of item 0's scores): as many cores at 0.975 or less as without them, 4 in 10, and times of 67 and more.

The falls drop from 30 of 56 cores to 8 of 48, which speaks for idle PE as part of their cause. But no execution came under 66.41, and 8 cores of 48 count as late, with an opening up to item 0's scores as in kernel 8 (0 of 56). Five of the eight, at 65.1 to 65.5, are of one execution in which every core took 65.1 or more; the profiled execution has none, so whether their clock rose late is not shown.

## Why the prediction was wrong

**The step that failed** is the weight of the rival "Slower, by the clock at the start", and it failed twice. First, "the gap is short and the warm matmuls stay" was taken as enough against it, and the sum prices the mask and the values at the higher level (0.45 and 0.5), so it puts a late rise at nothing. Kernel 3 shows that this is not enough: the mask pair moved, the warm products kept, and 9 of 32 cores count as late. Second, I gave the rival one chance, as if the program had one clock. It has eight, each rising at its own moment, and the slowest core is the time. With 8 of 32 cores late, a core's chance is a quarter, and if cores miss it independently (an assumption) 0.75 to the eighth power, a tenth, of the executions would come through; none of four did. The kernel before bears the assumption out: 43 of 392 cores late would make 0.61 of its executions long, and 31 of 49, 0.63, were. Seen so, a chance of 0.14 for a core would have been 0.7 for the time. It also shows what I left out of the forecast altogether: the kernel before misses the rise itself. Its 65.19 came from three executions without a late core, so part of the 2.2 is the luck of those.

**Its size** was too small: I had 1.4 lost. The transposition of items 1 to 3 alone starts 2.1 later on a late core (11.23 for 9.16), and kernel 3's late cores end 3.0 later: the clock stays low until 13.7, not just until item 0's scores, so the products after them are long too. That core 4 then loses the clock again, and ends at 68.0, I had not thought of; why it fell stays open.

**The opening's steps** were near on core 1, which had the clock and the earliest x: item 0's scores at 7.55 (forecast 7.7), the transposition at 9.16 (9.4), item 1's scores at 13.39 (13.8). On the same core before they came at 14.14, so 0.75 was won where I had 0.4. All of it was gone by item 3's scores, at 23.42 for 23.37 on that core; I had 0.1 left. But the order behind it has a cost that I didn't see: the statistics moved ahead of item 0's masked keys tie item 0 to the transfer of the other items' x. I had it land at 5.4 [rows 7]; it did on core 1, and at 6.26 on core 4. Kernel 1's 1.07 of idle PE is the same wait. That its 29 falls come from it is not shown: its one trace has no fall, and filling that gap (kernel 5) made them fewer without ending them.

**The keys' transfers** were right as a mechanism: the idle ahead of the cross scores shrank to 0.17 on all cores. The size is less sure. The scores came at 28.04 on core 1 (forecast 28.2), 0.8 sooner, but only 0.25 sooner on cores 0 and 2. Kernel 6 has only that edit and gains 0.75 in its one execution without a late core; between kernels 7 and 11, which differ by it, the medians differ by 0.3 (65.36 and 65.04). I had said 0.6.

**The arithmetic** is worth 0.77 in the new order (kernels 9 and 10) and costs 0.3 to 0.7 in the old one (kernel 4). Its terms: the product took 0.74 to 0.75 as said; a merger saves 0.08 (0.29 less 0.21) rather than the 0.19 I took from three mergers in a row, so that term was mis-sized by more than half; the start of centring moved with the rest (40.79 for 41.36 on core 1) instead of losing 0.2 to 0.3, though the wait at the factor grew by 0.2 as feared. Which terms make up for the merger was not separated. At the end core 1's last sum starts at 59.73 for 60.78. (The rival "Further shift" had a slip of its own: 0.3 more of the keys and 0.4 more of the additions on top of 0.7 make 1.4, not 1.3.) Spans of 62.1 to 62.7 on cores 0 to 2 for 63.1 are 0.4 to 1.0 won, and I had said 0.7, so the total fits these cores; as several of its terms were off, part of that is luck. Over six whole executions with the clock in order, and with the opening of before, the gain is 0.2 to 0.3 (kernel 9).

## What to carry to other kernels

Before moving PE work out of an opening, ask what keeps PE at work until its clock has risen, and price a miss (here 3.0) by the chance that *any* core misses; look at every core's span, not only at the slowest one's page, and at enough executions of the kernel before to know how often it misses too. In the kernel before one warm product took the late cores from 14 of 144 to 1 of 96 (kernel 7), and an early step that waits for a transfer should not stand ahead of the path of another item. Judge an arithmetic edit together with the order around it: the same edit was worth 0.77 in one and cost 0.3 to 0.7 in the other.

## What the runs showed of the hardware

- Cores with the same instructions raise their clock at different moments: 4.1 to 6.3 before, 5.2 to 14.0 after. The records of the granted clock start with the rise, so a core whose rise comes late can read a mean of 1.000 (kernel 3, core 1: 66.3, clock 1.000); lengths of known products show it (2.34 for 1.45). A late rise costs such a core 3.0.
- How many cores rise late moves with what PE does between 4 and 7: 14 of 144 in the kernel before and 1 of 96 with one warm product more (kernel 7); 8 of 32 in the changed kernel and 0 of 64 with three more (kernel 2).
- The clock also falls: on core 4 of kernel 8 it went to half from 11.1 to 14.5, around an idle PE of some 2.5, on its cores 1 and 3 around 1.52 and 1.47, and on the changed kernel's core 4 from 24.1 to 27.5, after 0.93. The same idle time stands with full clock elsewhere (1.60 on core 0 of kernel 8, 0.96 on core 3 of the changed kernel, 1.07 on core 4 of kernel 1), so what decides between them stays open.
- The landing of the same 192 KB of x varied by 0.9 between cores of one execution: their statistics, the first to wait for it, started at 5.39 on core 1 and at 6.26 on core 4.
- A merger of nine numbers takes 0.20 where one of six took 0.18. The three-operand product of 512 columns from PSUM takes 0.73 to 0.75, the two-operand one 0.67 to 0.69.
